# Attention in a fused vision tower: positions formed apart for four tiles, and added by an accumulating transfer

## What was changed

For tiles 0, 1, 4 and 5 the product of queries with position vectors is made by matmuls of its own, two tiles interleaved, as soon as the half's queries are copied; the products with keys follow later in another pair. The other four tiles keep both products in one set of matmuls, in other banks. SyncE writes positions in two transfers of 64 partitions. Reading them back is moved to GpSimd's queue: one transfer of 128 partitions per tile that adds what it reads to score in SBUF. The buffer rel_sb and VectorE's addition are gone. VectorE takes two query copies and gives two value copies to ScalarE; the mixing follows two tiles behind instead of three; the orders of ScalarE, VectorE and TensorE through the attention and at the start of the experts are written out anew, with two instead of four filler matmuls in the router.

```diff
--- before.py
+++ after.py
@@ -52,9 +52,17 @@
 RAW1 = F1 + 2 * X + 2 + 1
 
 
-def qkv_bank(n):
-
-    return (0, 1, 2, 3, 5, 6)[n % 6] if n < 12 else 4 + n % 4
+Q_BANK = ((0, 1, 2, 3), (3, 4, 7, 2))
+K_BANK = ((5, 6, 0, 1), (5, 1, 3, 4))
+V_BANK = (7, 2, 7, 2, 3, 4, 7, 2)
+POS_BANK = {0: 7, 1: 4, 4: 6, 5: 0}
+QK_BANK = {0: 3, 1: 4, 4: 5, 5: 6}
+BOTH_BANKS = {2: (5, 6), 3: (0, 1), 6: (0, 1), 7: (0, 1)}
+POS_PAIR = {0: 1, 1: 1, 4: 2, 5: 2}
+XT1_BANK = 2
...
@@ -226,31 +223,28 @@
                 sp.dma_start(b2s[e][:], moe0_b2[e]).then_inc(S["in_b2", e], 16)
 
             sp.wait_ge(S["pads_made"], 1)
+            def rel_rows(n, n2, mask):
+
+                return bass.AP(tensor=rel_dram.tensor, offset=n * P * 1024 + n2 * L * 1023 + mask * L,
+                               ap=[[1024, L], [2 * L, 2 * NP], [1, L]])
+
             for n in range(NREL):
-                sp.dma_start(bass.AP(tensor=rel_dram.tensor, offset=n * P * 1024 + L, ap=[[1024, P], [2 * L, 2 * NP], [1, L]]),
-                             pads[:]).then_inc(S["pads_out"], 16)
+                for n2 in range(2):
+                    sp.dma_start(rel_rows(n, n2, 1), pads[n2 * L:(n2 + 1) * L]).then_inc(S["pads_out"], 16)
             sp.dma_start(m1[:], moe1).then_inc(S["in_moe1"], 16)
-            sp.wait_ge(S["pads_out"], 16 * NREL)
+            sp.wait_ge(S["pads_out"], 32 * NREL)
 
 
             def write_rel(t):
                 n, k = t % NREL, t // NREL
                 sp.wait_ge(S["pos_ready"], t + 1)
                 if k:
-                    sp.wait_ge(S["rel_in", n], 32 * k)
-                sp.dma_start(bass.AP(tensor=rel_dram.tensor, offset=n * P * 1024, ap=[[1024, P], [2 * L, 2 * NP], [1, L]]),
-                             pos_sb[:, n]).then_inc(S["rel_out", n], 16)
-
-            write_rel(0)
-            for t in range(1, NREL):
+                    sp.wait_ge(S["rel_in", n], 16 * k)
+                for n2 in range(2):
+                    sp.dma_start(rel_rows(n, n2, 0), pos_sb[n2 * L:(n2 + 1) * L, n]).then_inc(S["rel_out", n], 16)
+
+            for t in range(NT):
                 write_rel(t)
-                read_rel(sp, t - 1)
-            read_rel(sp, NREL - 1)
-            write_rel(NREL)
-            for t in range(NREL + 1, NT):
-                write_rel(t)
-                read_rel(sp, t - 1)
-            read_rel(sp, NT - 1)
 
...
+
+                n, k = t % NREL, t // NREL
+                pool.wait_ge(S["qk_ready"], t + 1)
+                pool.wait_ge(S["rel_out", n], 32 * (k + 1))
+                pool.dma_start(score[:, t % NS].rearrange("p n b j -> p (n b) j"),
+                               bass.AP(tensor=rel_dram.tensor, offset=n * P * 1024 + L - 1,
+                                       ap=[[1024 - 1, P], [2 * L, 2 * NP], [1, L]]), accum_op=ALU.add)\
+                    .then_inc(S["rel_in", n], 16)
+
+            for t in range(6):
+                add_rel(t)
             for t in range(NT):
                 a = score[:, t % NS].rearrange("p n b j -> p (n b) j")
-                if t == 7:
+                if t in (2, 3):
+                    add_rel(t + 4)
+                if t == 6:
                     rstd_of(1, 0)
                 pool.wait_ge(S["prob_rsum"], t + 1)
                 pool.tensor_tensor(a, a, srow[:, 2, t].unsqueeze(2).broadcast_to([P, 8, L]), ALU.mult)\
...
+                    act.activation(pos_sb[:, t % NREL].rearrange("p h c -> p (h c)"), bank[POS_BANK[t]][:], ACT.Copy)\
+                        .then_inc(S["pos_ready"], 1)
+                else:
+                    act.activation(pos_sb[:, t % NREL].rearrange("p (n b) c -> p b n c", b=2), both(t)[:, :, :, 1], ACT.Copy)\
+                        .then_inc(S["pos_ready"], 1)
+
+            def copy_qk(t):
                 act.wait_ge(S["scores_full"], t + 1)
-                if t >= NREL:
-                    act.wait_ge(S["rel_out", t % NREL], 16 * (t // NREL))
-                act.activation(pos_sb[:, t % NREL].rearrange("p (b n) c -> p b n c", b=2), both[:, :, :, 1], ACT.Copy)\
-                    .then_inc(S["pos_ready"], 1)
-                if t >= NS:
-                    act.wait_ge(S["probs_turned"], t - NS + 1)
-                act.activation(score[:, t % NS].rearrange("p n b j -> p b n j"), both[:, :, :, 0], ACT.Copy)\
-                    .then_inc(S["qk_ready"], 1)
+                if t in QK_BANK:
+                    act.activation(score[:, t].rearrange("p n b j -> p (n b j)"), bank[QK_BANK[t]][:], ACT.Copy)\
+                        .then_inc(S["qk_ready"], 1)
+                else:
+                    act.activation(score[:, t].rearrange("p n b j -> p b n j"), both(t)[:, :, :, 0], ACT.Copy)\
+                        .then_inc(S["qk_ready"], 1)
 
             def exps(t):
                 act.wait_ge(S["shifted"], t + 1)
...
+            def first_weights(e):
                 act.wait_ge(S["in_raw", e], 16)
                 act.activation(w_hi[e][:], raw[e][:], ACT.Copy).then_inc(S["w_hi"], 1)
...
+
+            first_weights(0)
+            act.wait_ge(S["in_small"], 16)
+            for np_ in range(NP):
+                copy_q(0, np_)
+            copy_pos(0)
+            copy_pos(1)
+            first_weights(1)
+            act.activation(wg_hi[:], sml[:, WG0:WG0 + E0], ACT.Copy).then_inc(S["gate_w_hi"], 1)
+            turned_hi(1, XT1_BANK, slice(HALF, TOK))
+            copy_qk(0)
+            copy_qk(1)
+            copy_pos(2)
+            copy_qk(2)
+            copy_pos(3)
+            copy_qk(3)
+            copy_q(1, 2)
+            copy_q(1, 3)
+            copy_k(0)
             exps(0)
-            copy_scores(4)
+            copy_pos(4)
+            copy_pos(5)
+            copy_k(1)
             exps(1)
-            for t in range(2):
-                act.wait_ge(S["qkv_full"], 12 + 2 * NP + t + 1)
-                act.activation(v_sb[:, TH + t], bank[qkv_bank(12 + 2 * NP + t)][:], ACT.Copy).then_inc(S["v_ready_act"], 1)
-            copy_scores(5)
+            copy_k(2)
+            copy_k(3)
+            exps(2)
+            copy_qk(4)
+            copy_qk(5)
+            copy_pos(6)
+            copy_qk(6)
+            copy_v(4)
+            exps(3)
+            copy_v(5)
+            copy_v(6)
+            copy_v(7)
+            copy_pos(7)
+            copy_qk(7)
             for t in range(NT + 1):
                 if t >= 1:
                     act.wait_ge(S["probs_turned"], t)
@@ -476,14 +518,8 @@
                         act.wait_ge(S["heads_full"], t - 2)
                     act.activation(probs_t[:, (t - 1) % 2].rearrange("p n j -> p (n j)"), bank[4][:], ACT.Copy)\
                         .then_inc(S["probs_t"], 1)
-                if t == NT - 1:
-                    act.activation(spare[:, 2:3], mhalf[:, 0:1], ACT.Silu).then_inc(S["table"], 1)
-                if 2 <= t + 1 < NT:
-                    exps(t + 1)
-                if t and t + 5 < NT:
-                    copy_scores(t + 5)
-                if t == NT:
-                    turned_hi(2, 2, slice(0, HALF))
+                if t == 6:
+                    exps(7)
                 if t >= 1:
                     act.wait_ge(S["heads_full"], t)
...
@@ -492,9 +528,15 @@
                         act.activation(heads_t[:, (t - 1) % 3, :, b2 * L:(b2 + 1) * L],
                                        bank[5 + b2][:, 0:NP * L].rearrange("p (n i) -> p n i", n=NP), ACT.Copy)\
                             .then_inc(S["heads_t"], 1)
-
-
-            def silus(e, c, j):
+                if t in (1, 2):
+                    exps(t + 3)
+                if t == 4:
+                    exps(6)
+            turned_hi(2, 2, slice(0, HALF))
+            act.activation(spare[:, 2:3], mhalf[:, 0:1], ACT.Silu).then_inc(S["table"], 1)
+
...
-            def qkv_bank_free(n):
...
+            def one_half(to_bank, t, half, np_, keys):
+
+                img, h = 2 * t + half, 2 * np_ + half
+                for n2 in range(2):
+                    rows, to = slice(n2 * HD, (n2 + 1) * HD), (n2 ^ half) * L
+                    last = mm(bank[to_bank][to:to + L, h * L:(h + 1) * L], q_sb[rows, np_, img], k_emb[rows, np_, keys(img)],
+                              start=True, stop=True)
+                return last
+
+            def two_tiles(s, to_banks, keys, ready, pair):
+
+                for turn_ in range(2):
+                    if turn_:
+                        pe.wait_ge(S["half_full"], pair)
+                    for np_ in range(NP):
+                        if not turn_:
+                            ready(s // TH, np_)
+                        one_half(to_banks[s], s, turn_, np_, keys)
+                        last = one_half(to_banks[s + 1], s + 1, 1 - turn_, np_, keys)
+                    if not turn_:
+                        last.then_inc(S["half_full"], 1)
+                return last
+
+            def positions(s, pair):
+                two_tiles(s, POS_BANK, lambda img: B, q_copied, pair).then_inc(S["pos_full"], 1)
+
...
```

(224 more changed lines are left out.)

155 lines of the change are left out of this document (64 added, 91 removed).

## What the kernel has to compute

```python
def relative_causal_reshape(scores):
    s = scores.shape[-1]
    padded = jnp.pad(scores[..., ::-1], [(0, 0)] * (nd - 1) + [(0, s)])
    tmp = padded.reshape(padded.shape[:-2] + (2 * s * s,))
    tmp = tmp[..., :-s]
    tmp = tmp.reshape(tmp.shape[:-1] + (s, 2 * s - 1))
    return tmp[..., s - 1:]
...
proj = jnp.einsum('bsx,xAnh->Abnsh', x, qkv)
q, k, v = (proj[0], proj[1], proj[2])
q = q + q_bias[:, None, :]
a = jnp.einsum('bnqh,bnkh->bnqk', q, k) * scale
emb = jnp.einsum('sf,fnh->nsh', sins, positional)
pos_scores = jnp.einsum('bnqh,nvh->bnqv', q, emb) * scale
a = a + relative_causal_reshape(pos_scores)
a = a + mask
a = jax.nn.softmax(a, axis=-1)
o = jnp.einsum('bnqk,bnkh->bqnh', a, v)
return o.reshape(b, s, HEADS * HEAD_SIZE) @ out_w + out_b
```

## Baseline

| what | value |
|---|---|
| time, median of 3 executions | 224.79 us (224.66 to 225.09) |
| profiled execution, its own time | 225.37 us |
| its span from first to last instruction | 223.5 us |
| TensorE busy | 205.6 us (92%) |
| VectorE busy | 158.9 us (71%) |
| ScalarE busy | 132.4 us (59%) |
| GpSimd busy | 78.3 us (35%) |
| mean granted TensorE clock | 0.997 |
| share of PE in the chain that ended last | 73% |

### Profiler output for the unedited kernel

The page is one execution under the profiler, slowest core; times in us unless marked ns, Lnnn a source line. Parts: engine busy times, 40 slices in busy tenths (PEclk is TensorE's granted clock), DMA queues, the critical chain, the costliest instruction groups (busy, mean ns, idle before and its releaser), DMA issues.

```text
span 223.5 us, 4353 instructions
## 1 busy us (share of the span) xinstructions
PE 205.6 (92%) x1538; PEld 158.1 (71%) x1543; DVE 158.9 (71%) x364; ACT 132.4 (59%) x233; POOL 78.3 (35%) x75
## 2 busy tenths in 40 slices
PE   7998999998657999999999999999999889789993
PEld 2456676776557888778888888888888566379973
DVE  4378473688898589968777777777786867894323
ACT  5167657878557587676767676767662332554520
POOL 0006980025246011962535353535342303470000
PEclk9999999999999999999999999999999999999998
DMA  6999405948670000043323332320200000000003
GB/s 177 339 344 299 187 0 123 209 97 161 128 235 0 3 0 0 16 182 74 115 71 121 80 108 76 112 90 5 92 3 0 0 4 0 0 3 0 0 3 94
DMA packets 28066, 19.84 MB, mean 89 GB/s; under 512 B 23696, under 2 KB 25040, under 8 KB 27920
## 3 DMA queue, kind: packets, MB, share of 16 engines
q1 hardware_dynamic: 28048, 19.61, 30.8%
HBM read 15.90 MB, written 3.70 MB: 88 GB/s over the span
## 4 chain that ended last, share of the span: by engine, by line
PE 73%; DVE 13%; DMA 4%; ACT 4%; issue 3%; POOL 1%; SPq 1%; DVEq 0%
PE banks L611 17%; PE banks L613 16%; PE banks L612 16%; PE banks L625 4%; PE banks L963 3%; PE banks L721 3%; PE banks L635 2%; DMA rel_sb<-rel_dram 2%; PE banks L619 2%; PE banks L985 2%; PE banks L772 2%; PE banks L865 1%; DMA comb_dram<-comb_t 1%; DVE stats L1260 1%; DVE onehot L1343 1%
## 5 line engine op out<-in xcount | busy, mean ns | idle before, releaser
L504 ACT ACTIVATE banks<-banks,b 128x512 f32<-128x512 f32 x64 | 40.3, 662 | 17.0 <-PE banks L613 14.7
L1186 DVE TENSOR_TENSOR hid_lo<-banks,hid_hi 128x512 fp32r<-128x512 f32 x64 | 40.9, 679 | 0.0
L1195 DVE CAST hid_hi<-banks 128x512 fp32r<-128x512 f32 x32 | 21.9, 684 | 14.7 <-ACT banks L504 14.7
L319 POOL TENSOR_TENSOR w_lo<-raw,w_hi 128x1024 fp32r<-128x1024 f32 x8 | 19.2, 2402 | 25.1 <-ACT w_hi L515 24.2
L337 POOL TENSOR_TENSOR acc<-acc,scaled 128x512 f32<-128x512 f32 x15 | 19.5, 1297 | 18.9 <-DVE scaled L1235 18.8
L611 PE MATMUL banks<-xt_hi,w_hi 128*128 128x512 f32 x64 | 25.7, 401 | 0.0
L611 PE MATMUL banks<-hid_hi,w_hi 128*128 128x512 f32 x64 | 25.4, 397 | 0.2 <-DVE scaled L1235 0.2
L613 PE MATMUL banks<-xt_hi,w_lo 128*128 128x512 f32 x64 | 25.5, 398 | 0.0
L613 PE MATMUL banks<-hid_hi,w_lo 128*128 128x512 f32 x64 | 25.3, 396 | 0.0
L612 PE MATMUL banks<-hid_lo,w_hi 128*128 128x512 f32 x64 | 25.3, 395 | 0.0
L612 PE MATMUL banks<-xt_lo,w_hi 128*128 128x512 f32 x64 | 25.3, 395 | 0.0
(11 more groups left out here) (204 smaller groups left out, 425.2 us busy)
## 6 DMA issues: line engine op xcount, KB each, us to landing
raw<-moe SPq DMA_DIRECT2D x8, 512.0 KB, 4.9
comb_bc<-comb_dram SPq DMA_DIRECT2D x8, 512.0 KB, 4.4
m<-moe SPq DMA_DIRECT2D x1, 2060.0 KB, 8.7
rel_dram<-pos_sb SPq DMA_DIRECT2D x8, 256.0 KB, 3.1
rel_sb<-rel_dram SPq DMA_DIRECT2D x16, 128.0 KB, 3.5
x_in<-x_cols SPq DMA_DIRECT2D x2, 512.0 KB, 6.3
rel_dram<-pads SPq DMA_DIRECT2D x4, 256.0 KB, 6.9
qw<-qkv_w SPq DMA_DIRECT2D x1, 768.0 KB, 8.5
```

The costliest lines, as they stand in the source:

```text
L319: pool.tensor_tensor(w_lo[j][:], raw[j][:], w_hi[j][:].bitcast(F32), ALU.subtract)\
L504: act.activation(bank[ft][:], bank[ft][:], ACT.Silu, bias=b1[j][:, ft:ft + 1]).then_inc(S["silu"], 1)
L1186: dve.tensor_tensor(hid_lo[:, c, ft], bank[ft][:], hid_hi[:, c, ft].bitcast(F32), ALU.subtract)\
L1195: dve.tensor_copy(hid_hi[:, c, 2 * pair + 1], bank[2 * pair + 1][:]).then_inc(S["h_hi"], 1)
```

## Timing with the edit

Slower: a run takes 5.0% more time than it did.

| | before | after |
|---|---|---|
| time, median of 4 executions | 224.72 us (224.19 to 225.09) | 236.38 us (233.54 to 237.04) |
| ratio to before | | 1.0496 (1.0406 to 1.0587) |
| profiled execution, its own time | 225.37 us | 236.89 us |
| its span | 223.5 us | 235.1 us |
| TensorE / VectorE / ScalarE / GpSimd busy | 205.6 / 158.9 / 132.4 / 78.3 us | 211.5 / 157.2 / 132.3 / 88.8 us |

The change made the kernel 11.7 us slower. All of it arises in the attention: the first turn of the residual tiles comes 11.55 us later, and the span is 11.6 us longer.

The account below looks back on a forecast made before the run. The prediction took VectorE's work on the last tiles, after the shifted-position read, to bound 58 to 70 us, with TensorE close behind. Terms -4.0 - 0.4 + 0.9, about -3.5 us, gave 221.3 us, range 217.8 to 226.5.

Parts of the forecast that it names:

- Additions taken from VectorE bring the last tile nearer, -4.0 us: From 58 to 70 us, removing VectorE's eight additions (6.3 us) gains 3.5 to 4 us on the path, summed as -4.0.
- The price of the transfer, left at the plain read's: Reading shifted positions back: no row priced an adding transfer from GpSimd; nearest was the plain read, 4.93 us at worst.
- The room on GpSimd, about 2 us per issue: GpSimd, busy 2.08 and 3.46 of 6 us, has room for about 2 us of transfer issue per tile.
- The strongest way to the other side: Adding transfers some 3 us slower per tile hold GpSimd and all scalings: about 227 us; chance of slower 0.24.
- Two fewer fillers and split matmuls, -0.4 and +0.9 us: On TensorE, two fewer fillers save about 0.4 us; splitting four tiles' products costs 0.8 us plus waits, summed as +0.9.

## Afterwards

### Why the prediction was wrong

The prediction was a gain of 3.5 us, to 221.3 us with a range up to 226.5 us; the kernel took 236.38 us. The main cause is the transfer that adds: with the shifted positions read by plain transfers from SyncE and added by VectorE, in the otherwise changed kernel, the time was 225.44 us, so the adding transfer and the waits that hang on it cost 10.9 of the 11.7 us. The step that failed is the gain expected from VectorE's relief, together with a transfer price that was left at the plain read's.

- **Additions taken from VectorE bring the last tile nearer, -4.0 us: the wrong step.** The eight additions of 6.3 us are gone, but VectorE was not short of time any more; it was short of data. In the changed kernel it waited 11.4 us for landings of the adding transfer and was busy only 2.48 and 1.85 us of 6 from 40 to 52 us. An engine that looks full from 58 to 70 us was taken for the bound of the stage, and once the transfer had become slower the relay through DRAM bounded it instead. No run here took the additions away and left the transfer as fast as before, so whether 4.0 us would have come then stays open.
- **The price of the transfer, left at the plain read's.** No row of before had an adding transfer. It landed in 6.7 us at the median, 9.0 at most, where a plain read of a half tile before took 3.5 and 4.93 at worst on the chain. A plain read of the whole tile's bytes landed in 3.5 us from SyncE's queue, with which the kernel took 225.44 us, and in 4.4 us from GpSimd's, with which it took 229.79 us. So adding costs 6.6 us of the time, and GpSimd's queue with its waits the other 4.4. The Trainium skill, DMA: Bandwidth & Descriptors, SWDGE vs HWDGE vs iDMA, has it that accumulation per element is tied to GpSimd's path, so an adding transfer cannot be had without that queue; no run here tried another. By the fit in the Trainium skill, DMA: Bandwidth & Descriptors, Anatomy of one DMA, 2.0 us plus bytes over 436e3, a transfer of 262,144 bytes would take an estimated 2.6 us; measured were 4.4 and 6.7, and the measurement decides.
- **The room on GpSimd, about 2 us per issue: right.** An issue took 1.55 to 2.24 us, against 0.88 for the plain one. It wasn't the issue that cost, but what it waits for and what stands behind it: GpSimd stood 5.59 us at the transfer of tile 4, and its first scaling, behind that transfer, began at 55.27 us although VectorE's reciprocal for it began at 51.23 us. That the transfers would hold the scalings was said in the prediction's case for a slower kernel.
- **What the transfer waits for: not in the prediction.** Positions of tile 4 were formed early and copied from 42 us on, but an adding transfer needs its target too. The key products of tile 4 were copied by ScalarE behind tile 2's exponential (start 52.07 us), which waited for tile 2's transfer (landed at 50.6 us). So tile 4's transfer began at 53.48 us and landed at 60.19: one transfer's latency strung behind another's. Moving that exponential behind the copies started the transfer at 47.95 us and brought the time to 232.12 us, 4.3 us less. SyncE's read into a buffer of its own doesn't wait for the products. So the early positions of tile 4 gained nothing in the changed kernel, and the transfer's price depends on the order: with the adding transfer in the old order the kernel took 227.49 us, a ratio of 1.0134 (1.0105 to 1.0163) to before, about 3 us, against 10.9 us in the new order. The exponential accounts for 4.3 us of the difference, with the scalings that it held; how the rest is shared between VectorE's order and the clock, both below, was not separated.
- **The strongest way to the other side** was named as 3 us more of issue and landing per tile, 227 us, 2.2 above before. The direction and the added latency (6.7 against 3.5 us) were right, and in the old order the time came near it (227.49 us). In the new order the loss was 11.7 us: tile 2's transfer landed at 50.6 us behind a write of 7.04 us, and tile 4's, which waited for it, at 60.19.
- **Two fewer fillers and split matmuls, -0.4 and +0.9 us.** The second was sized too low. A separate set of 64 columns took 1.48 us for two tiles (row below), 0.74 for one, where the prediction took 0.62 from matmuls of other operands; both sets made apart come to 1.48 us for a tile against 1.03 together, an estimated 1.8 us of TensorE's time for four tiles instead of 0.8. What of it reached the end can't be read apart. All of the new order with plain reads, with these two terms and the rest in it, came out 0.34% (0.13 to 0.55%) slower than before, some 0.8 us; the two terms came to +0.5 us, that the two are close may be luck. One likely reason for the loss is VectorE's order, in which the reciprocals of the last tiles stood behind residual additions and so behind TensorE's mixing. The last tiles followed each other at 3.69 us both in the changed kernel and with plain reads. With the reciprocals ahead, in the changed kernel, the first turn of the residual tiles came 2.5 us sooner and the ratio fell from 1.0496 to 1.0333 (1.0280 to 1.0387); with plain reads this was not tried.

```profile
40.47 1.48 PE L731 MATMUL banks<-k_emb,q_sb 64*64 64x64 f32 x64
```

- **The clock: not in the prediction.** TensorE's granted clock, full before, was 0.70 to 0.73 on average between 58 and 76 us (between the levels of 1.2 and 2.4 GHz), after two stretches in which it was busy 3.86 and 3.24 us of 6. With plain reads from SyncE it was busy 5.91 and 4.42 us in them and the clock stayed at 1.00. But with the adding transfer in the old order it was busy 3.37 and 3.21 us of 6 in two stretches, and in the kernel before 3.42 and 3.62, and the clock stayed at 1.00 too; so these busy times don't tell when it falls, and that the waiting lowered it is likely but not shown. With 26 filler matmuls in the gaps the ratio was 1.0364 (1.0332 to 1.0397) instead of 1.0496 (1.0406 to 1.0587), and three of five executions had a mean granted clock of 0.992 to 1.000. So an estimated 3 us of the loss was the clock's own. It is a part of the 10.9 us and not beside them, since with plain reads from SyncE the clock was 0.992 to 1.000.

### What to carry to other kernels

A transfer that adds saves the compute engine an addition and ties the transfer to its target: it can start only when the target stands, and nothing runs ahead of it. Before moving work into a transfer, ask what the relieved engine would wait for next, and follow one tile through the relay: source ready, target ready, issue, landing. When an in-order engine copies the target behind something that itself waits for an earlier transfer, latencies add up; here moving that one instruction gave 4.3 us, where leaving out eight additions brought no gain. And what stands behind the transfer on the engine that issues it is held with it.

### What the hardware showed unexpectedly

- Adding made 8320 packets out of 2.10 MB where a plain read on the same queue made 640, and took 2.8 times the DMA engines' time (24.5 against 8.7 us of all sixteen). The writes beside it landed later: that of tile 2 took 7.04 us, and the median was 3.4 us, where with plain reads from SyncE the median was 2.7 and the longest 3.3 us.
- VectorE's shift (score minus the row maximum, both in SBUF) took 2.91 and 1.86 us for tiles 4 and 5 while GpSimd issued transfers and scaled; with plain reads from SyncE all eight took 0.650 to 0.692 us. The timelines of the changed kernel, VectorE and then GpSimd:

```profile
61.38 2.91 DVE L1213 TENSOR_TENSOR score<-score,srow 128x512 f32<-128x512 f32 x1
...
65.07 1.86 DVE L1213 TENSOR_TENSOR score<-score,srow 128x512 f32<-128x512 f32 x1
```

```profile
61.11 1.56 POOL L323 DMA_DIRECT2D score<-rel_dram  x1 [2.44 <-DMA rel_dram<-pos_sb]
62.06 1.68 POOL L337 TENSOR_TENSOR score<-score,srow 128x512 f32<-128x512 f32 x1
63.56 1.73 POOL L323 DMA_DIRECT2D score<-rel_dram  x1
```

The shift that began at 61.38 us ended at 64.29, after GpSimd's scaling had ended at 63.74. By the Trainium skill, SBUF — State Buffer, SBUF: two separate sides, a VectorE operation with two inputs in SBUF and a GpSimd operation that reads SBUF exclude each other for a whole instruction. The trace agrees in that the shift ended 0.55 us behind the scaling, close to the 0.65 us that it takes by itself. With plain reads from GpSimd's queue the case is cleaner: a scaling (L340) began at 56.28 us, a shift (L1219) at 56.92, and the shift ended at 57.89, 0.56 us behind the scaling.

```profile
56.28 1.05 POOL L340 TENSOR_TENSOR score<-score,srow 128x512 f32<-128x512 f32 x1
```

```profile
56.92 0.97 DVE L1219 TENSOR_TENSOR score<-score,srow 128x512 f32<-128x512 f32 x1
```

But the shift of 2.91 us had begun 0.68 us ahead of the scaling, while the transfer's issue ran (61.11 to 62.67 us). So the scaling alone doesn't explain it; what share the issue had, no run here separates.
